# Up projection in Strassen's seven products on exact integer halves, down projection with its weight tiles in the outer loop

## The diff under test

- The up projection is computed for two row blocks (the 128x1024 quarters x11, x12, x21, x22 of the quantized rows, contraction halves side by side) and two column groups (w_up quarters b11, b12, b21, b22) at a time by Strassen's seven products: 16 blocks of seven products of 8 matmuls. The operands are small whole numbers, and all sums of two are exact in bf16 (rows) and fp8 (weights).
- The weight sums (five per column group pair) are made on DVE during the retrieval stage, from fp8 quarters read back from DRAM, and stored in wsum8; weights and sums are loaded per column group pair into two slots of 28 KB per partition. The column group pair is the outer loop.
- The row sums (five per row block pair) are made on DVE from the transposed rows.
- ACT copies the first three products of a block from PSUM, DVE forms the four outputs with eight adds and subtractions, and four passes write the rows with their maxima. All eight row blocks are thus complete only in the last four blocks.
- The down projection has the weight tile as its outer loop and the row block as its inner one, with all rqT and all eight output tiles resident.
- The last output row block is finished half on ACT and half on DVE, and stored in two pieces; the output projection's first cells start before the last two gated pieces; twelve matmuls on a zeroed tile run at the very start; and the steps that carry the weights' magnitude sums are shifted a little.

The diff, cut to its core (semaphore declarations and unchanged helpers left out):

```diff
         break
-    if _step % 8 not in (4, 5):
-        MAG_STEPS[_step] = "a" if _step % 8 < 4 else "v"
+    if _step % 8 not in (4, 5) and _step not in (2, 3) or _step in (12, 20):
+        MAG_STEPS[_step] = "a" if _step % 8 < 6 else "v"
         MAG_ORDER.append(MAG_STEPS[_step])
...
+        wmix = [tile("wmix0", 128, 7 * 4096, F8, 128 * K), tile("wmix1", 128, 7 * 4096, F8, 0)]
+        part = [[tile("part%d_%d" % (i, k), 128, CH, F32, at * K) for k, at in enumerate(ats)]
+                for i, ats in enumerate(((208, 210, 174, 92), (58, 60, 62, 94)))]
+        quad = [tile("quad%d" % i, 128, 4 * 1024, F8, (160 + 4 * i) * K) for i in range(2)]
+        sums = tile("sums", 128, 5 * 1024, F8, 168 * K)
...
+        wdn = [tile("wdn%d" % u, 128, NCI * CH, F8, at * K) for u, at in enumerate((96, 112, 42, 0))]
+        rbuf = [tile("r%d" % i, 128, DI, BF16, at * K)
+                for i, at in enumerate((96, 104, 112, 120, 42, 50, 176, 184))]
...
-        rqT = [tile("rqT%d" % ss, 128, DI, BF16, 8 * K * ss) for ss in range(8)]
-        yd = [tile("yd%d" % i, 128, D, F32, (128 + 8 * i) * K) for i in range(4)]
+        rqT = [tile("rqT%d" % i, 128, DI, BF16, at * K)
+               for i, at in enumerate((128, 136, 144, 64, 72, 80, 156, 32))]
+        yd = [tile("yd%d" % i, 128, D, F32, at * K)
+              for i, at in enumerate((88, 16, 164, 176, 184, 192, 200, 24))]
...
-            for j in range(6):
-                g.dma_start(wup[j][:], wup8.ap()[j * 128:(j + 1) * 128, :]).then_inc(wu_in[j], 16)
+            def mixed_weights(k):
+                slot = wmix[k % 2]
+                g.dma_start(slot[:, 0:4096], wup8.ap()[k * 128:(k + 1) * 128, 0:4096]).then_inc(wu_in[k], 16)
+                g.dma_start(slot[:, 4096:8192], wup8.ap()[(k + 4) * 128:(k + 5) * 128, 4096:8192]).then_inc(wu_in[k], 16)
+                g.dma_start(slot[:, 8192:28672], wsum8.ap()[k * 128:(k + 1) * 128, :]).then_inc(wu_in[k], 16)
...
+            g.wait_ge(sums_st, 16 * 16)
+            mixed_weights(0)
...
-            g.wait_ge(cell_mm, UP)
-            for j in (6, 7):
-                g.dma_start(wup[j][:], wup8.ap()[j * 128:(j + 1) * 128, :]).then_inc(wu_in[j], 16)
+            g.wait_ge(cell_mm, 32)
+            mixed_weights(1)
...
-            g.dma_start(wdn[2][:], wdn8.ap()[256:384, :]).then_inc(wd_in[2], 16)
...
-            g.wait_ge(cell_mm, UP + 32)
-            g.dma_start(wdn[0][:], wdn8.ap()[0:128, :]).then_inc(wd_in[0], 16)
-            g.wait_ge(cell_mm, UP + 48)
-            g.dma_start(wdn[1][:, 0:8192], wdn8.ap()[128:256, 0:8192]).then_inc(wd_in[1], 16)
-            g.wait_ge(cell_mm, DN)
-            g.dma_start(wdn[1][:, 8192:16384], wdn8.ap()[128:256, 8192:16384]).then_inc(wd_in[1], 16)
+            g.wait_ge(u_mm, 28)
+            mixed_weights(2)
+            g.wait_ge(u_mm, 56)
+            mixed_weights(3)
...
+            def down_weights(u):
+                for c0 in (0, 8192):
+                    g.dma_start(wdn[u][:, c0:c0 + 8192], wdn8.ap()[u * 128:(u + 1) * 128, c0:c0 + 8192]
+                                ).then_inc(wd_in[u], 16)
+            def residual(ss):
+                g.dma_start(yd[ss][:], x2d.ap()[ss * 128:(ss + 1) * 128, :]).then_inc(x2_in[ss], 16)
+            g.wait_ge(sq_s, 8)
+            down_weights(0)
             g.wait_ge(x2_st[0], 64)
             g.wait_ge(x2_st[1], 64)
-            g.dma_start(yd[0][:], x2d.ap()[0:128, :]).then_inc(x2_in[0], 16)
-            g.dma_start(wdn[3][:], wdn8.ap()[384:512, :]).then_inc(wd_in[3], 16)
-            for ss in range(1, 8):
-                if ss >= 4:
-                    g.wait_ge(out_st[ss % 4], 16)
-                g.dma_start(yd[ss % 4][:], x2d.ap()[ss * 128:(ss + 1) * 128, :]).then_inc(x2_in[ss % 4], 16)
+            g.wait_ge(u_mm, 7 * 16)
+            g.wait_ge(blk_v, 16)
+            residual(0)
+            residual(1)
+            residual(2)
+            residual(7)
+            g.wait_ge(sq_s, 16)
+            down_weights(1)
+            g.wait_ge(sq_s, 28)
+            residual(3)
+            g.wait_ge(sq_s, 32)
+            residual(4)
+            g.wait_ge(rq_v, 32)
+            residual(5)
+            down_weights(2)
+            for k in range(4):
+                g.wait_ge(rt_in[k], 16 * 8)
+            residual(6)
+            down_weights(3)
...
+            def fetch_quad(k):
+                g_, q = divmod(k, 4)
+                for at, (j, c0) in enumerate(((g_, 0), (g_, 4096), (g_ + 4, 0), (g_ + 4, 4096))):
+                    sy.dma_start(quad[k % 2][:, at * 1024:(at + 1) * 1024],
+                                 wup8.ap()[j * 128:(j + 1) * 128, c0 + q * 1024:c0 + (q + 1) * 1024]
+                                 ).then_inc(quad_in[k % 2], 16)
+            def store_sums(k):
+                g_, q = divmod(k, 4)
+                sy.wait_ge(sums_v, k + 1)
+                dst = wsum8.ap()[g_ * 128:(g_ + 1) * 128, :].rearrange("p (o c) -> p o c", o=5)
+                sy.dma_start(dst[:, :, q * 1024:(q + 1) * 1024], sums[:].rearrange("p (o c) -> p o c", o=5)
+                             ).then_inc(sums_st, 16)
+                if k + 2 < 16:
+                    fetch_quad(k + 2)
...
+            def x_turned(dst, b, half):
+                sy.dma_start_transpose(dst.rearrange("p (s c) -> p s c", c=128),
+                                       xq[b % 2][:, half * 1024:(half + 1) * 1024]).then_inc(xt_in[b % 2], 16)
...
             for b in range(8):
+                i = b // 2
                 sy.wait_ge(xq_v, b + 1)
-                sy.dma_start_transpose(xqT[:, b * D:(b + 1) * D].rearrange("p (s c) -> p s c", c=128), xq[b % 2][:]
-                                       ).then_inc(xt_in[b % 2], 16)
+                if i >= 2:
+                    sy.wait_ge(mix_v, i - 1)
+                if i == 3:
+                    sy.wait_ge(cell_mm, 32)
+                if b % 2 == 0:
+                    x_turned(mix[i][:, 0:1024], b, 0)
+                    x_turned(x12[i % 2][:], b, 1)
+                else:
+                    x_turned(x21[i % 2][:], b, 0)
+                    x_turned(mix[i][:, 1024:2048], b, 1)
...
-            for ss in range(8):
+            for ss in range(7):
                 sy.wait_ge(ob_s, ss + 1)
-                sy.dma_start(out.ap()[ss * 128:(ss + 1) * 128, :], yd[ss % 4][:]).then_inc(out_st[ss % 4], 16)
-            for i in range(4):
-                sy.wait_ge(out_st[i], 32)
+                sy.dma_start(out.ap()[ss * 128:(ss + 1) * 128, :], yd[ss][:]).then_inc(out_st, 16)
+            sy.wait_ge(ob_v, 1)
+            sy.dma_start(out.ap()[7 * 128:8 * 128, 1024:2048], yd[7][:, 1024:2048]).then_inc(out_st, 16)
+            sy.wait_ge(out_st, 16 * 9)
...
+            t.wait_ge(warm_v, 1)
+            t.wait_ge(wq_in[2], 16)
+            for _ in range(12):
+                t.matmul(ps[7][:, 0:CH], sig[5][:, 0:128], sig[5][:], start=True, stop=True)
...
+            def output_part(ss, ht, dc0, dc1):
+                for dc in range(dc0, dc1):
+                    mm = t.matmul(ps[bank_of(WO + 4 * ss + ht)], lsT[:, dc * OWN + ss * 128: dc * OWN + (ss + 1) * 128],
+                                  wos[ht][:, dc * CH:(dc + 1) * CH],
+                                  start=(dc == 0), stop=(dc == NCK - 1))
+                return mm
+            r_last = {cell_bank_of(CELL["r", n // 8, n % 8]): n + 1 for n in range(R_EARLY, 128)}
+            t.wait_ge(t_ev, 14)
+            for ht in range(2):
+                t.wait_ge(r_v, r_last[bank_of(WO + ht)])
+                t.wait_ge(wo_in[ht], 64)
+                output_part(0, ht, 0, 14)
             turned(14)
             turned(15)
+            t.wait_ge(wo_in[2], 64)
+            output_part(0, 2, 0, 14)
+            t.wait_ge(t_ev, 16)
+            for ht in range(3):
+                output_part(0, ht, 14, NCK).then_inc(cell_mm, 1)
+            t.wait_ge(wo_in[3], 64)
+            output_part(0, 3, 0, NCK).then_inc(cell_mm, 1)
             def cell_bank(c):
                 if c >= 8:
                     t.wait_ge(cell_ev, c - 7)
...
-                    dst = cell_bank(c)
+                    cell_bank(WO + 4 * ss + ht)
+                    output_part(ss, ht, 0, NCK).then_inc(cell_mm, 1)
+            def product(m, a, b):
+                n, k = divmod(m, 7)
+                g, i = divmod(n, 4)
+                if m >= 8:
+                    n0, k0 = divmod(m - 8, 7)
+                    if k0 < 3:
+                        t.wait_ge(kept_s, 3 * n0 + k0 + 1)
+                    if k0 >= 2:
+                        t.wait_ge(read_v, 5 * n0 + k0 - 1)
+                for kb in range(8):
+                    mm = t.matmul(ps[up_bank(m)], mix[i][:, a * 1024 + kb * 128: a * 1024 + (kb + 1) * 128],
+                                  wmix[g % 2][:, b * 4096 + kb * CH: b * 4096 + (kb + 1) * CH],
+                                  start=(kb == 0), stop=(kb == 7))
+                mm.then_inc(u_mm, 1)
+            for n in range(16):
```

(201 more changed lines are left out.)

74 lines of the change are left out of this document (34 added, 40 removed).

## The computation

```python
def attn(x):
    q, k, v = x @ w_q.T, x @ w_k.T, x @ w_v.T
    mem_out = _retrieve(q, memories, memory_norms)      # sigma(q) @ 4 matrices of 2048x2048, weighted
    local_out = _local_causal_attention(q, k, v)        # 16 heads of 128
    g = sigmoid(gate)
    return (g * mem_out + (1.0 - g) * local_out) @ w_o.T

def _act_quant(x, bits=8):
    scale = 127 / clip(max(abs(x), axis=-1), 1e-5, None)
    return clip(round(x * scale), -127, 127) / scale

def _weight_quant(w):
    s = clip(mean(abs(w)), 1e-5, None)
    return clip(round(w / s), -1.0, 1.0) * s

def ffn(x):
    h = square(relu(_act_quant(x) @ _weight_quant(w_up).T))
    return _act_quant(h) @ _weight_quant(w_down).T

x = layernorm(x + attn(x))
x = layernorm(x + ffn(x))
```

## The kernel as it stood

| what | value |
|---|---|
| time before, median of 3 | 1957.1 us (1955.75 to 2191.41) |
| profiled execution | 1956.81 us; span 1955.3 us on the slowest core, 1943.9 to 1955.3 us over the cores |
| granted TensorE clock, mean | 0.994 to 0.996 |
| TensorE (PE) busy | 1895.8 us (97%), 11209 matmuls |
| DVE / ACT / POOL busy | 954.0 / 670.9 / 96.6 us |
| up projection's matmuls (line 796) | 1024 records, 223.0 us |
| down projection's matmuls (line 810) | 1024 records, 221.3 us |
| TensorE's wait for x at the start | 21.3 us |
| transposes rqT<-rq, 128x1024 | 32, 3.1 us from issue to landing |
| DMA | 299.98 MB, mean 153 GB/s |

### Profiler output for the unedited kernel

The page is one execution under the profiler, slowest core; times in us unless marked ns, Lnnn a source line. Parts: engine busy times, 40 slices in busy tenths (PEclk is TensorE's granted clock), DMA queues, the critical chain, the costliest instruction groups (busy, mean ns, idle before and its releaser), DMA issues.

```text
span 1955.3 us, 31219 instructions; the slowest of 8 cores (1943.9 to 1955.3 us)
## 1 busy us (share of the span) xinstructions
PE 1895.8 (97%) x11209; PEld 1034.5 (53%) x11356; DVE 954.0 (49%) x1495; ACT 670.9 (34%) x1113; POOL 96.6 (5%) x162
## 2 busy tenths in 40 slices
PE   5999999999999999999999999999999999999998
PEld 2444447677686776767544444444444444444443
DVE  1334544777777776664444545453465433322222
ACT  1343535776776676666400000000122211110000
POOL 4000000000000000011000000001000000000000
PEclk9999999999999999999999999999999999999999
DMA  9978775777677764446966876675456523262211
GB/s 156 178 174 210 254 220 130 206 205 212 191 180 193 221 174 118 115 106 145 177 161 173 202 162 162 174 172 92 174 164 161 149 44 86 54 194 76 86 44 43
DMA packets 126753, 299.98 MB, mean 153 GB/s; under 512 B 59531, under 2 KB 73740, under 8 KB 111500
## 3 DMA queue, kind: packets, MB, share of 16 engines
q0 software_dynamic: 21728, 121.66, 30.4%
q1 hardware_dynamic: 104876, 176.32, 30.3%
HBM read 323.13 MB, written 37.75 MB: 185 GB/s over the span
## 4 chain that ended last, share of the span: by engine, by line
PE 80%; DMA 10%; DVE 4%; ACT 3%; issue 3%; POOL 0%; DVEq 0%; ACTq 0%; SPq 0%; POOLq 0%
PE ps_all L640 22%; PE ps_all L810 11%; PE ps_all L796 10%; PE ps_all L620 10%; PE ps_all L630 8%; PE ps_all L597 5%; DMA swst<-wupB 4%; PE ps_all L725 3%; PE ps_all L692 3%; PE ps_all L709 3%; DMA yb<-x_own 2%; PE ps_all L577 2%; ACT pp L906 1%; PE ps_all L783 1%; DMA swst<-wdnB 1%
## 5 line engine op out<-in xcount | busy, mean ns | idle before, releaser
L640 PE MATMUL ps_all<-membuf,sigT 128*128 128x512 bf16 x2003 | 442.6, 379 | 2.5 <-issue 0.2
L640 PEld LDWEIGHTS ps_all<-membuf,sigT 128*128 128x128 bf16 x2048 | 199.3, 98 | 236.0
L1078 DVE TENSOR_REDUCE nmax<-ps_all 128x1 f32<-128x256 f32 (+7 forms) x128 | 173.7, 1357 | 177.7 <-PE ps_all L695 177.6
L630 PE MATMUL ps_all<-vw,xTb 128*128 128x256 bf16 x2048 | 235.6, 274 | 0.3 <-ACT lsT L858 0.3
L620 PE MATMUL ps_all<-xTb,kw 128*128 128x512 bf16 x993 | 229.1, 381 | 1.8 <-issue 0.3
L796 PE MATMUL ps_all<-wup,xqT 128*128 128x512 fp8e4 x1024 | 223.0, 381 | 2.3 <-DMA wup<-wup 2.3
L810 PE MATMUL ps_all<-wdn,rqT 128*128 128x512 fp8e4 x1024 | 221.3, 379 | 1.1 <-DMA wdn<-wdn 1.1
L630 PEld LDWEIGHTS ps_all<-vw,xTb 128*128 128x128 bf16 x2048 | 198.3, 98 | 23.0 <-issue 0.5
L597 PE MATMUL ps_all<-xTb,wq 128*128 128x512 bf16 x879 | 195.9, 379 | 1.9 <-issue 1.4
L906 ACT ACTIVATE pp<-ps_all,nmax 128x256 bf16<-128x256 f32 (+7 forms) x128 | 156.5, 1222 | 73.8 <-DVE nmax L1078 72.9
L796 PEld LDWEIGHTS ps_all<-wup,xqT 128*128 128x128 bf16 x1024 | 100.5, 98 | 124.7 <-issue 5.0
(11 more groups left out here) (127 smaller groups left out, 1631.3 us busy)
## 6 DMA issues: line engine op xcount, KB each, us to landing
swst<-wupB SPq DMA_DIRECT2D x64, 512.0 KB, 5.1
swst<-wdnB SPq DMA_DIRECT2D x64, 512.0 KB, 7.3
wstB<-wupB SPq DMA_DIRECT2D x64, 512.0 KB, 6.1
membuf<-memB POOLq DMA_DIRECT2D x32, 1024.0 KB, 16.2
wstA<-wdnB SPq DMA_DIRECT2D x25, 1024.0 KB, 14.0
wq<-wqB POOLq DMA_DIRECT2D x16, 512.0 KB, 48.2
kw<-wkB POOLq DMA_DIRECT2D x8, 1024.0 KB, 12.2
vw<-wvB POOLq DMA_DIRECT2D x8, 1024.0 KB, 11.7
```

Source lines behind the costliest of these rows:

```text
L630: mm = t.matmul(dst[:, 0:256], xTb[:, c0 + dc * CH: c0 + dc * CH + 128], vw[:, dc * 256:(dc + 1) * 256], start=(dc == 0), stop=(dc == NCK ...
L640: mm = t.matmul(dst, sigT[dc][:, ss * 128:(ss + 1) * 128], membuf[i % 5][:, dc * 512:(dc + 1) * 512], start=(dc == 0), stop=(dc == NCK - 1))
L1078: v.tensor_reduce(nmax[:, c:c + 1], scores(step), AX.XY, ALU.max, negate=True).then_inc(mx_v, 1)
```

## On the chip

Change in run time: +1.7%.

The changed kernel takes 1986.2 us (median of 4 runs, 1981.3 to 1998.6) against 1953.3 to 1957.1 us for the kernel before in the same comparison: ratio 1.0167, 95% interval 1.0108 to 1.0226. It is slower by 1.7%, where 1930 us, 1.4% faster, had been forecast. (Some executions of any of these kernels have the cores of one die at a much lower granted clock, up to 2271 us; every ratio and range here leaves them out.) The profiled execution took 1985.5 us, with a span of 1983.9 us on its slowest core, core 5; the cores lie between 1949.4 and 1983.9 us and their mean granted clock between 0.981 and 0.990, where it was 0.994 to 0.996.

What follows compares the result with a forecast made beforehand. The prediction took TensorE to bound the feed-forward stages, as matmul count times pace. Its sum was 1957 - 27.9 - 3 - 2 - 1 + 3.5 + 1 + 2 = 1930 us, 8 in 10 between 1919 and 1948.

Steps and rivals of the forecast that it cites:

- Seven products remove 128 matmuls of 0.218 us, 27.9 us: Up projection: 896 matmuls in place of 1024, at 0.218 us each, minus 27.9 us.
- The twenty transposes of the first down pass, beside the loads, cost 2 us: First down pass: twenty transposes needed at four per 7 us, beside weight and residual loads, plus 2 us.
- The start of the up stage waits for the last output cell, 1 us: Between output projection and up stage: the up stage's start waits for the last output cell, plus 1 us.
- The weight sums in the retrieval stage are free: Mostly between 1000 and 1300 us: about 90 us of added DVE work and 19 MB of transfers cost nothing.
- DVE ends the up stage behind, 3.5 us: Last three up blocks: DVE ends some 10 us behind, the first down cell covers 7 us, plus 3.5 us.
- Small gains: Earlier output products minus 3 us, halved last row's ACT pass and store minus 2, warm matmuls at the start minus 1.
- The head start of the output products: First output products run ahead of the last transposed pieces, removing some 3 us of waits of 2.4 and 1.6 us.
- The end: Last row: its ACT pass of 2.09 us and its 1 MB store are cut in half, minus 2 us.
- The way to lose that the prediction named last: DVE's in-order waits starve TensorE, 3 us per up block and 20 us in first down pass: 1998 us; slower had 0.04.

Runs made afterwards that it cites:

- a kernel with its down stage untouched: The changed kernel with the one wait ahead of the up stage replaced by a wait for each of the first eight products: ratio 1.0163 (1.0102 to 1.0225).

## Review

### Why the prediction was wrong

The main cause of the measured outcome is the down stage: 34.0 us longer in the mean over the cores, where 5.5 us had been forecast. With the column group pairs of the up projection outside, all eight row blocks become whole only at its very end, and so 20 of the 32 DMA transposes into the down stage's operand fall into the first pass of the down projection, together with loads of weights and residuals. Beside these loads the transposes come late, and TensorE waits 6.6 to 31.1 us a core for them, 20.2 in the mean. With the second and later weight tiles and all residual loads held back behind the transposes no core waited for them, the down stage went from 255.6 to 229.8 us in the mean, and the time from 1.0167 to 1.0028 of the kernel before (1961.75 us). With DVE's program order changed alone and the loads left where they are it stayed at 1.0146. Two smaller losses come on top: 21 us at the start of the up stage, which use up most of what the seven products save, and 6.6 us in the retrieval stage.

Step by step:

- *Seven products remove 128 matmuls of 0.218 us, 27.9 us.* Right in kind and nearly in size: in the mean over the cores 896 matmuls took 195.6 us and 1024 had taken 221.7, 26.1 us less. The 0.218 us were those of the slowest core (223.0 us); six of the eight had 221.2 to 221.5 us. The 28.0 us between the two slowest cores meet the forecast by luck.
- *The twenty transposes of the first down pass, beside the loads, cost 2 us.* This step failed, and it is the largest. It asked only for the rate at which the transposes are needed, four per 7 us, and put nothing down for what a load in flight does to one. Two things go into that. The first is the work of the DMA engines. Alone, a transpose of 128x1024 takes them 1.35 us (194 GB/s at a share of 1.02), so twenty need 27 of the pass's 56 us. The loads issued before the last of them has landed are seven residual blocks and two weight tiles, 11.5 MB; at the 339 to 377 GB/s at which such loads ran alone behind the transposes that is 31 to 34 us more. The sum, about 59 us, is an estimate from these rows; it is above 56, and on core 5 the first of these loads is issued 12 us into the pass. The second is the order. Where loads ran at full rate the engines moved one packet of each kind in turn (288 of each in 5 us), so the 1024 packets of one transpose, 64 for each of 16 engines, need some 20 us at 309 ns for a load's packet (an estimate). The landings bear it out: some 16 to 23 us beside such loads, 3.0 alone. The kernel before had them already, 20.0 to 23.3 us at the most on each core, behind a median of 3.1. So all eight cores waited 3.6 to 5.7 us for the first transposes behind the first 6.3 MB of loads. What came after differed from core to core, from 1.8 to 26.6 us. On the two worst cores, from 1760 us on, transposes took up to 31.6 and 32.2 us, and where the DMA share stood above 1 only 65 to 158 GB/s moved; the sum of the work doesn't give that.
- *A price of waiting that was left out: the clock.* The down stage is 34.0 us longer in the mean, while its waits sum to about 27 (20.2 for transposes, 4.7 for DVE, 1.8 for the first weight tile); the matmuls' own busy time makes up the rest, 229.0 us in place of 221.3. On core 5 the same 1024 matmuls were busy for 233.8 us in place of 221.3: in the 10 us from 1790 the granted clock was 0.50, the 1.2 GHz level, and 0.67 in the 10 us before, right where TensorE had been idle. The Trainium skill, page "TensorE: Matmul & The Clock Gate", part 1, names the same two levels and ties the lower one to an idle TensorE; the trace agrees.
- *The start of the up stage waits for the last output cell, 1 us.* This step failed too: 21.2 us in the mean (19.1 to 23.6). The output projection has always been a serial loop of a store, a reload of the residual (6.3 us), an add and the norm. It takes 17.2 us a row block in the mean (16.6 in the kernel before), where TensorE needs 13.9. Before, this lag was invisible: the up stage began at once on row block 0, whose transposed rows were long there, and the eight banks carried it (DVE's last output cell came 17 us after TensorE had gone on). Now the first product waits for that last cell. The wait itself is not the cause: with one wait per bank in its place the first products moved up by 21 us, TensorE waited 12.1 us for ACT's first copy and 5.2 for the banks, and the up stage ended as before (ratio 1.0163). With the reload cut to 32 KB, 2.0 us each, on top of the kernel with the loads held back, the loop fell to 14.9 us a row block, the gap from 19.6 to 6.4 us, and the time by 17 us (1.0028 to 0.9941), of which the gap is 13. So of the 26 us that the seven products save, 6.1 are left in the length of the up stage.
- *The weight sums in the retrieval stage are free.* This step failed on about half of the cores. The work fits, as was said (DVE is busy for 98 us with it, 90 had been forecast), but DVE takes its work in order and waits for the store of the sums before (22.3 us at once on one core); the retrieval stage grew by 6.6 us in the mean and by up to 15.1. Without the sums, in the kernel with the loads held back, it took 464 us on each core in place of up to 484, and the time fell by 19 us, from 1.0028 to 0.9929: the slowest cores were those that had lost most here. That the wait does it, and not the sums' transfers, is read from the trace and was not tried by itself.
- *DVE ends the up stage behind, 3.5 us.* Right in kind and size: TensorE waited 4.6 us for DVE at the second down cell, and nowhere within the products.
- *Small gains.* The head start of the output products was put at 3 us. In the changed kernel it doesn't show; without the sums, retrieval and output projection together took 575.4 us in the mean, 6.2 less than in the kernel before, so something of that size is there and the sums hid it. Behind the warm matmuls the first 64 matmuls on x ran for 14.2 us in place of 16.8, of which 1.5 us in the mean are left at the start of the attention, where 1 was put. The end is 1.1 us shorter in place of 2. The attention stretch became 5.9 us shorter, which was not forecast; the steps that carry the magnitude sums were shifted there, and that this is the reason was not tried.

The way to lose that the prediction named last was DVE's in-order waits, for the quads and the transposes, at 3 us per up block and 20 us in the first down pass, 1998 us in all. It has something of what happened in the retrieval stage, where DVE did wait in order, but for the store of its sums. In the up blocks there were no such waits. In the down pass its 20 us meet the measured 20.2 by luck: with DVE's order changed the waits stayed at 13.3 us, about what a kernel with its down stage untouched had (13.6), and with the loads held back they were gone. The forecast left two chances in ten for everything outside 1919 to 1948 us, which was too little for a pass in which transposes and loads meet.

What stays open: why the transposes slow down so much more on some cores than on others. In the same execution core 6 waited only 6.6 us for transposes, where cores 3 and 5 waited 31, with the same program; and in a kernel whose down stage was untouched the mean was 13.6 us in place of 20.2. On core 5 from 1780 to 1790 us a transpose's packet lasted 152 ns in the mean in place of 21, though only 41 load packets started in that time. A delayed packet lasted as long as one or two load packets (309 ns each). With the loads cut into pieces of 2 KB, whose packets the trace has at 4 KB, the delayed packets lasted about half as long but were nearly twice as many, and the time did not fall (1993 us at best). So the length of the loads' packets plays a part and is no remedy. Which resource holds them, no run here tells.

### What to carry to other kernels

Turning a loop inside out moves the moment at which each row block is whole. List every transfer and transpose that the new order bunches into one pass, sum their time as DMA work (bytes over the rate at which rows show that kind alone), and compare it with the pass. Read the longest time to landing too, and not the median alone: it shows what a transpose costs beside loads. Then put loads that are needed later behind what is needed now. Ask also which lag the old order was hiding: a serial loop of 17 us beside 14 us of matmuls costs nothing until the next stage needs its last result first. And work that fits into an engine's idle time is not free where it brings a wait for a single-buffered store into an in-order program.

### What the runs showed of the hardware

- Transposes by DMA, SBUF to SBUF, of 128x1024 in bf16: 1.35 us each at full DMA share, 194 GB/s. The Trainium skill, page "DMA: Bandwidth & Descriptors", section "Latency and other measured facts", gives 261 GB/s for one kernel's transposes; by that figure one would take about 1.0 us (an estimate), and the measurement here decides.
- Beside large loads the landing of one transpose went from a median of 3.3 us up to 32.2 us (8.7 us at most over the cores with the loads held back; 23.3 us at most in the kernel before).
- With loads at full rate, 288 packets of transposes (256 bytes) and 288 of the loads' queue moved in the same 5 us, and 543 of each with load packets of 4096 in place of 8192 bytes.
- Loads of 2 KB for each partition were recorded as packets of 4096 bytes, loads of 8 KB as packets of 8192 bytes.
- A wait of TensorE costs more than its own length: 37.5 us idle on core 5 came with 12.5 us more of busy time for the same matmuls.
- A sum of two 128x1024 fp8 tiles on DVE took 1.22 us, one of two bf16 tiles of that size 0.69 us, the same as 128x512 in f32.
